# A graph network of four layers: the node stage of the last layer moved into its pass over the edges, and the summing pass with its matmul operands exchanged

**Profiler page.** How to read it: one execution, slowest core, us unless ns; L and a number is a source line. 1 busy time by engine, 2 the same in 40 slices (tenths; PEclk the granted TensorE clock), 3 DMA queues, 4 the chain that set the end, 5 groups by cost and what they waited for, 6 DMA issues and landing times. The chain is left out here.

```text
span 10256.8 us, 163020 instructions
## 1 busy us (share of the span) xinstructions
PE 6150.3 (60%) x29938; PEld 5333.6 (52%) x29939; DVE 5395.1 (53%) x16729; ACT 2031.0 (20%) x8047; POOL 6332.7 (62%) x6578
## 2 busy tenths in 40 slices
PE   2333333347999999998533333333999644444446
PEld 1333333334777777777533333332999544444444
DVE  5444444433777777776755555554555433333332
ACT  0000000001444444444200000000222122222222
POOL 4777777750777777771377777776000177777773
PEclk6555555555999999998655555555555555555555
DMA  4111111110222222221112111221222111111111
GB/s 138 26 26 26 26 26 26 26 20 27 53 53 54 53 54 53 54 53 41 31 53 53 53 53 53 52 53 48 82 82 82 33 27 27 27 27 27 27 27 24
DMA packets 460620, 453.96 MB, mean 44 GB/s; under 512 B 158348, under 2 KB 348605, under 8 KB 459931
## 3 DMA queue, kind: packets, MB, share of 16 engines
q0 software_dynamic: 211664, 227.12, 10.8%
q1 hardware_dynamic: 245689, 223.10, 8.3%
q10 hardware_dynamic: 3218, 3.20, 0.2%
HBM read 366.46 MB, written 86.41 MB: 44 GB/s over the span
## 5 line engine op out<-in xcount | busy, mean ns | idle before, releaser
L1564 POOL DMA_INDIRECT work<-x_saved,work x1564 | 1485.7, 950 | 1463.5 <-ACT work L1583 987.1
L1362 POOL DMA_INDIRECT scattered<-work x1664 | 1631.0, 980 | 849.6 <-issue 506.0
L364 POOL DMA_INDIRECT work<-message_table,work x1664 | 1604.2, 964 | 823.3 <-issue 505.9
L364 POOL DMA_INDIRECT work<-in_x_dram,work x1664 | 1597.8, 960 | 553.5 <-issue 399.2
L1391 PE MATMUL psum<-X,work 128*128 x3328 | 817.1, 424 | 1329.8 <-DVE work L1429 1281.0
L424 PE MATMUL psum<-work 128*128 128x65 f32 x3328 | 817.1, 424 | 1301.4 <-DMA work<-in_x_dram,work 1268.2
L1608 PE MATMUL psum<-work 128*128 x3904 | 935.9, 426 | 1068.2 <-ACT work L1589 1059.8
L1391 PEld LDWEIGHTS psum<-X,work 128*128 128x128 f32 x3328 | 740.8, 328 | 1406.3 <-issue 1406.3
L424 PEld LDWEIGHTS psum<-work 128*128 128x128 f32 x3328 | 740.9, 328 | 1377.6 <-issue 1354.0
L1608 PEld LDWEIGHTS psum<-work 128*128 128x128 f32 x3904 | 862.6, 328 | 1141.6 <-issue 1141.6
L1626 DVE TENSOR_SCALAR work<-iota_row,arena 128x128 f32<-128x128 f32 x1952 | 552.6, 363 | 1297.3 <-PE psum L1608 1297.2
(11 more groups left out here) (268 smaller groups left out, 8989.6 us busy)
## 6 DMA issues: line engine op xcount, KB each, us to landing
work<-scattered SPq DMA_DIRECT2D x488, 136.0 KB, 2.1
work<-reset_rows SPq DMA_DIRECT2D x416, 128.0 KB, 3.0
work<-rel_rows SPq DMA_DIRECT2D x416, 128.0 KB, 3.1
work<-in_x_dram,work POOLq DMA_INDIRECT x1664, 2.4
work<-message_table,work POOLq DMA_INDIRECT x1664
scattered<-work POOLq DMA_INDIRECT x1664, 2.2
work<-x_saved,work POOLq DMA_INDIRECT x1564, 2.5
edge_rows<-arena SPq DMA_DIRECT2D x1, 7488.0 KB, 20.5
```

Of the source, the lines that this page charges most:

```text
L364: pool.indirect_dma_start(ring_rows(b % RING, i), None, table, bass.IndirectOffsetOnAxis(ap=slots[:, b, i:i + 1], axis=0)).then_inc(landed ...
L1362: pool.indirect_dma_start(s.scattered, bass.IndirectOffsetOnAxis(ap=at, axis=0), rows[:, b, i, :], None).then_inc(sent[b], 16)
L1564: pool.indirect_dma_start(ring[:, b, i, :], None, table, bass.IndirectOffsetOnAxis(ap=slots[:, b, i:i + 1], axis=0)).then_inc(landed[b], 16)
```

**Starting point.**

| | before |
|---|---|
| time, median of 3 runs | 10240.8 us (10240.31 to 10241.36) |
| the profiled execution's own time | 10258.5 us |
| its span in the trace | 10256.8 us |
| PE, PEld busy | 6150.3 us (60%), 5333.6 us (52%) |
| DVE, ACT, POOL busy | 5395.1 us (53%), 2031.0 us (20%), 6332.7 us (62%) |
| granted TensorE clock, mean | 0.616 of full |

**Task.**

```python
def _layernorm(x, eps=1e-05):
    m, v = mean(x, -1), var(x, -1)
    return (x - m) / sqrt(v + eps)

x = _layernorm(x + L0(x, src, dst))        # gather x[src], sum by dst, two dense layers
x = _layernorm(x + L1(x, ...))             # messages, mean/min/max/std by dst, gated update

def L2(x):                                  # grouped by src
    alpha = edge_weight[:, None] * (concat([x[src], x[dst]], -1) @ weight)
    sums, counts = segment_sum(alpha, src), segment_sum(ones, src)
    return sums / maximum(counts, 1)[:, None] + bias
x = _layernorm(x + L2(x))

def L3(x):                                  # grouped by src too
    agg = segment_sum(x[dst] * edge_weight[:, None], src)
    return agg @ W + b
return _layernorm(x + L3(x))
```

**Patch.**

- `pass_sum`: the gathered rows (66 columns) become the loaded weights and the one-hot matrix (128 columns) passes through; the sums of a bucket lie as 66 partitions x 128 nodes, so the addition is 128 elements wide. The clearing of the sums moves behind the first two one-hots.
- `node_sums` for layer 2 is written anew for turned sums: `x` is turned and multiplied by the upper half of the weight, the sums by the lower half; scaling by the count comes after. Its loop is unrolled.
- `pass_gather` takes in the node stage of layer 3, normalisation and store included: each of 25 groups of four tiles is worked on in the pass's ticks, from tick 396 on. The weight moves from ScalarE's multiplication into the one-hot matrix; slot numbers come by small DMAs instead of ScalarE copies; SyncE tells TensorE of arrivals.
- `pass_gin`: the one-hots of a batch are made by four `tensor_scalar` instead of one `tensor_tensor`.

```diff
@@ -55,6 +55,10 @@
 PAIRS = GROUPS_E + NT - 1
 PAIRS_UP = -(-PAIRS // P) * P
 OUTSIDE = 1 << 16
+ADD_LAG = 2
+NODE_TICK = GROUPS_E - 1 + 4 - 1 + ADD_LAG + 1
+NODES_FROM = NODE_TICK // 8
+assert PAIRS % 8 == 0 and NODE_TICK == NODES_FROM * 8 + 4
 NF = 9
 SRC, DST, FIRST, LAST, EW, W, EA = 0, 1, 2, 3, 4, 5, 6
...
+def pair_rounds(eng, tick, behind):
...
+    for b in range(ROUND):
+        tick(0, b, None)
+    with eng.Fori(1, NODES_FROM) as r:
+        for b in range(ROUND):
+            tick(r * ROUND, b, None)
+    for b in range(ROUND):
+        tick(NODES_FROM * ROUND, b, NODES_FROM)
+    with eng.Fori(NODES_FROM + 1, PAIRS // ROUND) as r:
+        for b in range(ROUND):
+            tick(r * ROUND, b, r)
+    for b in range(behind):
+        k = PAIRS // ROUND + b // ROUND
+        tick(k * ROUND, b % ROUND, k)
...
+def node_group(k, b, late):
...
+    if k is None or (b - late) % GRP:
+        return None
+    g = k * (ROUND // GRP) + (b - late - NODE_TICK) // GRP
+    return g if not isinstance(k, int) or 0 <= g < GROUPS else None
 
...
                     wait(dve, part_ready, base + (b - lag - 1))
-                    v.tensor_tensor(onehot[:, b % 2], s.iota_row[:, :].unsqueeze(1).broadcast_to((P, B4, P)),
-                                    s.rel_col[:, steps4(base, b, lag)].unsqueeze(2).broadcast_to((P, B4, P)),
-                                    ALU.is_equal).then_inc(onehot_ready, 1)
+                    for i in range(B4):
+                        at = bass.ds((base + (b - lag)) * B4 + i, 1)
+                        m = v.tensor_scalar(onehot[:, b % 2, i], s.iota_row[:, :], s.rel_col[:, at], None, ALU.is_equal)
+                    m.then_inc(onehot_ready, 1)
                 if b % 4 == 3 and not isinstance(base, int):
...
@@ -1449,7 +1476,7 @@
     wk = Carver(s.work)
     onehot = wk.f32(2 * B4 * P).rearrange("p (r t n) -> p r t n", r=2, t=B4)
     ring = wk.f32(ROUND * B4 * SENT).rearrange("p (r t f) -> p r t f", r=ROUND, t=B4)
-    sums = s.arena[:, 0:NTP * F]
+    sums = s.arena[0:F, 0:NTP * P]
     names = ("onehot_ready", "part_ready", "added", "kept")
     onehot_ready, part_ready, added, kept = (s.sem("sum_" + n) for n in names)
     landed = [s.sem(f"sum_landed{k}") for k in range(ROUND)]
@@ -1486,7 +1513,7 @@
                 pe.wait_ge(onehot_ready, q + 1)
                 wait(pe, added, q)
                 for i in range(B4):
-                    m = nc.tensor.matmul(s.bank(PART + b % 2)[:, 0:F], onehot[:, b % 2, i, :], ring[:, b, i, 0:F],
+                    m = nc.tensor.matmul(s.bank(PART + b % 2)[0:F, 0:P], ring[:, b, i, 0:F], onehot[:, b % 2, i, :],
                                          start=i == 0, stop=i == B4 - 1)
                 m.then_inc(part_ready, 1)
             rounds(pe, tick, 0, total=PAIRS)
...
             def tick(base, b):
                 q = base + b
                 if live(base, b, 2, PAIRS):
-                    dve.load([at], s.pair_offset[0:1, bass.ds(base + (b - 2), 1)])
-                    to = sums[:, bass.ds(dve.snap(at, min_val=0, max_val=NT * F), F)]
+                    dve.load([at], s.pair_bucket[0:1, bass.ds(base + (b - 2), 1)])
+                    to = sums[:, bass.ds(dve.snap(dve.snap(at, min_val=0, max_val=NT) * P), P)]
                 if live(base, b, 0, PAIRS):
                     wait(dve, part_ready, base + (b - 1))
                     dve.wait_ge(landed[b], loads(base))
@@ -1524,15 +1550,18 @@
                                            scalar=s.pair_first[:, bass.ds(q, 1)],
                                            in1=s.iota_row[:, :].unsqueeze(1).broadcast_to((P, B4, P)),
                                            op0=ALU.subtract, op1=ALU.is_equal).then_inc(onehot_ready, 1)
+                if isinstance(base, int) and base + b == 1:
+                    v.memset(sums, 0.0).then_inc(added, 1)
                 if live(base, b, 2, PAIRS):
                     dve.wait_ge(part_ready, base + (b - 1))
                     dve.wait_ge(added, base + (b - 1))
-                    v.tensor_tensor(to, s.bank(PART + b % 2)[:, 0:F], to, ALU.add).then_inc(added, 1)
+                    v.tensor_tensor(to, s.bank(PART + b % 2)[0:F, 0:P], to, ALU.add).then_inc(added, 1)
             rounds(dve, tick, 2, total=PAIRS)
             dve.wait_ge(added, PAIRS + 1)
 
 
...
-def pass_gather(nc, s):
+def pass_gather(nc, s, A, out):
...
+    rowsT = wk.f32(2 * GRP * P)[0:C, :].rearrange("p (r n) -> p r n", r=2)
+    y, square = (wk.f32(2 * GRP * C).rearrange("p (r t f) -> p r t f", r=2, t=GRP) for _ in range(2))
+    total, spread, scale = (wk.f32(2 * GRP).rearrange("p (r t) -> p r t", r=2) for _ in range(3))
     sums = s.arena[:, 0:NTP * F]
...
         @block.gpsimd
         def _(pool):
             def tick(base, b):
-                pool.wait_ge(slots_ready, base + (b + 1))
+                pool.wait_ge(slots_landed[b], base * (16 // ROUND) + 16)
...
             def tick(base, b):
-                sp.load([last], s.pair_last[0:1, bass.ds(base + b, 1)])
-                sp.reg_alu(steps, last, 1, ALU.max)
-                sp.wait_ge(part_ready, sp.snap(steps, min_val=1, max_val=PAIRS))
-                sp.sem_inc(freed, 1)
-            rounds(sp, tick, 0, total=GROUPS_E - RING)
+                if live(base, b, 0, GROUPS_E):
+                    sp.dma_start(slots[:, b, :], s.sorted_dst[:, steps4(base, b)]).then_inc(slots_landed[b], 16)
+                if live(base, b, RING, GROUPS_E - RING):
+                    sp.load([last], s.pair_last[0:1, bass.ds(base + (b - RING), 1)])
+                    sp.reg_alu(steps, last, 1, ALU.max)
+                    sp.wait_ge(part_ready, sp.snap(steps, min_val=1, max_val=PAIRS))
+                    sp.sem_inc(freed, 1)
+                if live(base, b, ARRIVAL_LAG, GROUPS_E):
+                    r = (b - ARRIVAL_LAG) % RING
+                    sp.wait_ge(landed[r], landing(base) if b >= ARRIVAL_LAG else landing(base - ROUND))
+                    sp.sem_inc(arrived, 1)
+            sp.dma_start(weight, A["L3_gnn_W"]).then_inc(weights_loaded, 16)
+            for t in range(GRP):
+                sp.dma_start(bias[:, t * C:(t + 1) * C], A["L3_gnn_b"].unsqueeze(0)).then_inc(weights_loaded, 16)
+            rounds(sp, tick, ARRIVAL_LAG, total=GROUPS_E)
+            for k in range(ROUND):
+                sp.wait_ge(slots_landed[k], 16 * (GROUPS_E // ROUND))
+
...
+            def tick(base, b, k):
+                q = base + b
+                if live(base, b, 0, PAIRS):
+                    pe.load([at], s.pair_tile[0:1, bass.ds(q, 1)])
+                    pe.reg_alu(tile, at, 0, ALU.max)
+                    pe.reg_alu(group, tile, 2, ALU.logical_shift_right)
...
+                    of = pe.snap(pe.snap(slot, min_val=0, max_val=(RING - 1) * B4) * C1)
+                    pe.wait_ge(arrived, pe.snap(group, min_val=0, max_val=GROUPS_E - 1) + 1)
+                    pe.wait_ge(onehot_ready, q + 1)
+                    wait(pe, added, q)
+                    for i in range(B4):
+                        m = nc.tensor.matmul(s.bank(PART + b % 2)[:, 0:C], onehot[:, b % 2, i, :],
+                                             ring_flat[:, bass.ds(of + i * C1, C)], start=i == 0, stop=i == B4 - 1)
+                    m.then_inc(part_ready, 1)
+                if (g := node_group(k, b, 0)) is not None:
+                    pe.wait_ge(rows_ready, g + 1)
+                    wait(pe, rowsT_ready, g - 1)
+                    turn_group(nc, s, rows[:, b // GRP % 2], s.bank(TURN + b // GRP % 2), F).then_inc(turned, 1)
+                if (g := node_group(k, b, 1)) is not None:
+                    pe.wait_ge(rowsT_ready, g + 1)
+                    wait(pe, y_ready, g - 1)
+                    to = s.bank(OUT + b // GRP % 2)
+                    nc.tensor.matmul(to[:, 0:GRP * C], s.ones_row[:, :], bias, start=True, stop=False)
+                    for t in range(GRP):
+                        m = nc.tensor.matmul(to[:, t * C:(t + 1) * C], rowsT[:, b // GRP % 2, t * P:(t + 1) * P], weight,
+                                             start=False, stop=t == GRP - 1)
+                    m.then_inc(out_psum, 1)
+            pair_rounds(pe, tick, ROUND)
 
         @block.scalar
         def _(act):
-            def tick(base, b):
-                if live(base, b, 0, GROUPS_E):
-                    nc.scalar.copy(slots[:, b, :], s.sorted_dst[:, steps4(base, b)]).then_inc(slots_ready, 1)
-                if live(base, b, LAG, GROUPS_E):
-                    r = (b - LAG) % RING
-                    act.wait_ge(landed[r], arrival(base, r) if b >= LAG else arrival(base - ROUND, r))
-                    for i in range(B4):
-                        at = bass.ds((base + (b - LAG)) * B4 + i, 1)
-                        m = nc.scalar.activation(ring[:, r, i, 0:C], ring[:, r, i, 0:C], ACT.Copy, scale=s.sorted_weight[:, at])
-                    m.then_inc(weighted, 1)
-            rounds(act, tick, LAG, total=GROUPS_E)
-
...
```

(233 more changed lines are left out.)

41 lines of the change are left out of this document (7 added, 34 removed).

**Predicted.** The prediction took GpSimd's gathers to bound the last pass and TensorE at half clock the summing pass. Its sum was 10241 - 135 - 260 - 30, about 9815 us, range 9750 to 10125.

**Outcome.** The edit saved 3.5% of the run time.

The kernel after takes 9877.9 us (median of 4 runs, 9873.9 to 9881.8) against 10240.6 us before (4 runs): ratio 0.9645, 95% interval 0.9633 to 0.9657, so 363 us or 3.5% faster. The two profiled executions are 379 us apart (spans 10256.8 and 9877.6 us); the execution of before in the trace was 18 us above its median.

The account below looks back on a forecast made before the run.

Parts of the forecast that it names:

- the full clock: Summing pass: with 128 columns passing, TensorE was expected at 2.4 GHz, 488 steps taking about 570 us instead of 832, 260 us less.
- the rival that it stays at half: Summing pass: clock stays at 0.50 because only 66 array columns hold weights; no gain there, kernel about 10105 us; chance 0.38.
- a step of 1.15 to 1.2 us bound by VectorE: Summing pass: TensorE's step falls to about 0.9 us, so VectorE bounds with 752 ns, an addition of roughly 0.3 us, and waits.
- The moved node stage: Last pass: the last node stage moves under the gathers at unchanged pace; a 15 to 20 us tail remains, about 135 us go.
- even in its work: Node stage of layer 2: the rewritten stage was counted as even.
- 30 us gained if the full clock lasted into it: Node stage behind the summing pass: some 30 us less if it stays at the higher clock.
- the four `tensor_scalar` are hidden by the gathers: First pass: the four instructions making the one-hots are hidden by its gathers; no term in the sum.
- The way to slower that was named: Summing pass: weight load and passing no longer overlap, some 320 ns an instruction at half clock, pass 1260 us, kernel about 10535 us.

**Why the prediction was right, and where its sum was off.**

**Main cause.** The summing pass fell from 833 to 589 us because TensorE's granted clock there rose from half to full, 0.50 to 1.00, once 128 columns instead of 66 pass for each weight load. That is 244 of the 379 us between the two profiled executions (spans of 10256.8 and 9877.6 us). In the kernel before, with nothing changed but that the 66 columns pass twice, the clock was 1.00 as well, the pass took 575 us and the kernel 10022 us against 10294 us of the kernel before on the same chip. So it is the passing columns and not the exchanged operands. The forecast expected the full clock, left 0.38 to the rival that it stays at half, and took a step of 1.15 to 1.2 us bound by VectorE; it measured 1.21 us (751 ns one-hot, 280 ns addition, the rest waits). It counted 832 to 570 us; 589 were measured.

**The moved node stage.** The forecast was that the 154 us behind the last gather shrink to 15 to 20 us with the gathers' pace unchanged, 135 us less. Measured were 25.7 us, 128.6 us less, and 1.25 us per gather as before. The tail is longer than forecast because two groups of tiles are still open when the last gather has landed, and they go through TensorE, ScalarE and VectorE one after the other. The last pieces of the chain of waits in the kernel after (start, length, instruction) show the two passes through it:

```profile
9856.49 1.97 PE psum L1651 x8
9858.46 0.87 PE psum L660 x4
9859.35 0.59 ACT work L1685
...
9864.24 0.43 DVE work L1747
9866.25 1.08 PE psum L660 x4
9867.35 0.59 ACT work L1685
...
9872.25 0.43 DVE work L1747
```

**The node stage of layer 2: the step that failed.** The rewritten stage was counted as even in its work, plus 30 us gained if the full clock lasted into it. It cost 23 us instead (138.5 to 161.3 us between summing pass and first gather), 53 us beside the forecast and most of the 63 us by which the kernel's 9877.9 us lie above the forecast 9815. Two things were wrong. First, the work is not even. TensorE's groups of the stage before, at half clock:

```profile
L1725 PE MATMUL psum<-work 128*128 128x64 f32 x200 | 49.2, 428 | 0.0
L1723 PE MATMUL psum<-work,ones_row 1*128 1x256 f32 x50 | 30.4, 710 | 0.0
L633 PE MATMUL psum<-ident,work 128*128 128x128 f32 x100 | 26.4, 422 | 3.4 <-DMA work<-in_L_gnn_bias_dram 3.4
```

and after:

```profile
L1799 PE MATMUL psum<-work 64*128 64x64 f32 x200 | 49.2, 424 | 0.0
L1795 PE MATMUL psum<-work,arena 66*128 66x66 f32 x200 | 45.4, 409 | 0.0
L660 PE MATMUL psum<-ident,X 128*65 128x128 f32 x100 | 27.6, 432 | 4.8 <-DMA work<-in_L_gnn_weight_dram 4.8
```

The products of the sums and of `x` are now two sets of matmuls, and 45.4 us of them replace 30.4 us of bias: 122 us in sum against 106. From the first to the last matmul that makes 16 of the 23 us; the other 7 lie before and behind them. Second, the clock fell back to 0.50 with TensorE 100% busy. This was tested: letting the columns pass twice in that stage changed nothing (0.50, 9882 us), letting them pass twice on all 128 rows of the array gave 1.00 and 9838 us, 40 us less than the 9878 us of the kernel after (on another chip; the stretch itself is 51 us shorter in the trace). So with the columns passing twice it was the rows left out, half of the 128, that kept the clock down; all rows with the columns passing once were not tried. At the full clock the stretch between summing pass and first gather took 110 us, 28 us less than in the kernel before, near the 30 us of the forecast: what failed is that the full clock was to last into the stage, and that its work was to be even. The trace of the kernel before held a sign of it: in the first node stage, at granted clock 0.50 and TensorE 100% busy (2300 to 2400 us), a third of its time is this group, with 128 columns loaded and 512 passing, but on 64 rows:

```profile
L715 PE MATMUL psum<-work 64*128 64x512 f32 x34 | 35.2, 1138 | 0.0
```

The forecast had cited that stage for its rival, that 66 loaded columns may be too few; but its products load 128 columns each, and only the transposes load 65.

**The first pass: a term that was missing.** The forecast held that the four `tensor_scalar` are hidden by the gathers. VectorE is busier with them, but the pass is 19 us shorter in the traces: a gather that GpSimd issues while VectorE's one-hot instruction reads two SBUF operands takes up to 1.47 us instead of 0.94. From 200 us on, the trace of before has 49 gathers of over 1 us, each issued inside that instruction, 17 us in excess; the trace of after has six, none over 1.02 us. With this part alone the kernel before took 10239 us against 10294 us on the same chip. How much of it stands in the 363 us between the medians is open: the profiled execution of before was 18 us above its median.

**The sum.** Forecast: -135 (tail), -260 (summing pass), -30 (clock in the node stage), nothing else. Measured in the traces: -129, -244, +23, -19 in the first pass, -3 in the last, -7 elsewhere. Without the first pass the measured terms sum to -360, close to the 363 us between the medians. The way to slower that was named, weight load and passing no longer overlapping, did not occur: 3,896 instructions kept TensorE busy for 504 us, 129 ns each, where the forecast's way to slower had 320 ns at half clock, so 160 at full clock; and between 7300 and 7400 us passing was busy for 86 us and loading for 73 us, so the two overlap. The rival with the clock at half in the summing pass did not occur either.

The Trainium skill, page "TensorE: Matmul & The Clock Gate", section "What's actually happening", has the clock follow how busy TensorE has been. This case's traces agree only in part: at 100% busy the clock stayed at 0.50 in the summing pass before and in the node stage after, and at 86 to 89% busy in the summing pass after it was 1.00. Busy is here the share that the profile shows.

**What to carry to other kernels.**

Where TensorE is 100% busy at half clock, look at what its matmuls pass: with few columns per weight load, or with half of the rows, passing more columns (even the same ones twice) over all 128 rows can double the speed for no more weight loads: the node stage went from 84 to 175 instructions in 20 us with both. Which of the two a stage lacks has to be tried: the summing pass had its rows and needed columns, and in the node stage twice the columns did nothing without the rows. Check each stage by itself: here the clock fell from 1.00 to 0.50 between the summing pass and the node stage behind it. Where GpSimd's indirect DMAs pace a pass, keep VectorE's instructions with two SBUF inputs out of it, even if they are fewer and shorter; here it was worth 16 to 43 us of a pass of 2100.

**What was not expected of the hardware.**

- Giving TensorE twice the columns made it faster: a summing pass of 833 us at 66 columns took 575 us at 132, same weights, clock 0.50 against 1.00.
- The rows count: the node stage passed 132 and 128 columns on 66 and 64 rows at clock 0.50 with TensorE 100% busy, and the same columns on 128 rows at 1.00. The added rows held only zeros in the passing operand, so rows that add nothing to the product raised the clock too.
- With 66 columns loaded and 66 passing, the clock averaged 0.80 to 0.88 over stretches of 100 to 200 us, changing between 0.50 and 1.00 (0.50 from 7223 to 7228 us, 1.00 from 7230 to 7249 us).
- A gather issued 0.08 us into a 0.69 us instruction of VectorE with two SBUF operands took 1.43 us instead of 0.94. From 200 us on, every one of the 49 gathers of over 1 us in the first pass of the kernel before was issued inside such an instruction, and with four `tensor_scalar` in its place there was none.
